# Moving the shared-expert activation ahead of the previous group's output stage, with two HS buffers, in a fused attention and mixture-of-experts kernel

## The edit

The eight-tile tail of the previous group is now emitted after the two Silu activations (into HS) and the two VectorE multiplies (in HS) of the shared expert, and no longer before them. As the tail still reads the previous group's HS, there are two buffers: even groups use HS, odd groups the first half of Vsb, the buffer of the attention's V, which lies idle in the feed-forward groups. The waits for both buffers are kept apart.

```diff
+            gp_ = (4 * seg + r) % 2
+            HSg = HS if gp_ == 0 else Vsb[:, 0:2, :]
...
                     ca[(nm, k)] = em("tensor", mk_a(), waits=xr + wf + bw(bn), inc="sp")
 
-            if pending_tail[0] is not None:
-                pending_tail[0]()
-                pending_tail[0] = None
-
             cs_ = {}
             for k in range(2):
                 bn = "A%d" % k
-                cs_[k] = em("scalar", lambda s, k=k: s.activation(
-                    out=HS[:, k, :], in_=pA[:, k, :], func=AF.Silu),
-                    waits=[("sp", ca[("a1", k)])] + ([state["hs_free"]] if k == 0 else []),
-                    inc="sa")
+                sw = [("sp", ca[("a1", k)])]
+                if k == 0:
+                    sw.append(state["hs_free2"][gp_])
+                    if gp_ == 1:
+                        sw.append(state.get("vsb_attn_done"))
+                cs_[k] = em("scalar", lambda s, k=k, HSg=HSg: s.activation(
+                    out=HSg[:, k, :], in_=pA[:, k, :], func=AF.Silu),
+                    waits=sw, inc="sa")
                 bank[bn] = ("sa", cs_[k])
             ch = {}
             for k in range(2):
                 bn = "B%d" % k
-                ch[k] = em("vector", lambda v, k=k: v.tensor_tensor(
-                    HS[:, k, :], HS[:, k, :], pB[:, k, :], op=ALU.mult),
+                ch[k] = em("vector", lambda v, k=k, HSg=HSg: v.tensor_tensor(
+                    HSg[:, k, :], HSg[:, k, :], pB[:, k, :], op=ALU.mult),
                     waits=[("sa", cs_[k]), ("sp", ca[("a2", k)])], inc="sv")
                 bank[bn] = ("sv", ch[k])
+
+            if pending_tail[0] is not None:
+                pending_tail[0]()
+                pending_tail[0] = None
...
-                                    ops.append((HS[:, k, 128 * q:128 * (q + 1)],
+                                    ops.append((HSg[:, k, 128 * q:128 * (q + 1)],
...
-                state["hs_free"] = ("sp", fin_last)
+                state["hs_free2"][gp_] = ("sp", fin_last)
```

More of the change, by code:

```diff
@@ L291, in build_nc @@
             "ofm_ready": {},
-            "ofm_free": None, "hp_free": None, "hs_free": None,
+            "ofm_free": None, "hp_free": None,
+            "hs_free2": {0: None, 1: None}, "vsb_attn_done": None,
             "gt_free": None, "zrt_free": None, "gtm_free": None,
@@ L482, in v_batch @@
                                ("sb", sb_done), ("sg", sg_done)] + bw(bn), inc="sp")
-                evw = [("sp", cv)] + ([state["vsb_free"]] if q4 == 0 else [])
+                evw = [("sp", cv)] + ([state["vsb_free"],
+                                       state["hs_free2"][1]] if q4 == 0 else [])
                 ev = em("scalar", lambda s, q4=q4, bn=bn: s.activation(
@@ L628, in do_av @@
                     state["vsb_free"] = ("sp", cavo)
+                    if hp == 7:
+                        state["vsb_attn_done"] = ("sp", cavo)
                 return cne, cno
@@ L817, in ffn_group, with tail @@
                 ln_pump()
-            def tail(seg=seg, r=r, chp_last=chp_last, ch=ch):
+            def tail(seg=seg, r=r, chp_last=chp_last, ch=ch, HSg=HSg, gp_=gp_):
                 fin_last = None
```

## The computation

```python
xn = layernorm(x)                                   # over the 1024 channels
# attention, causal, 16 heads of 64, on tokens 0, 4, 8, ... of each 2048 segment
x = x + scatter(mha(xn[every 4th token], w_in, b_in, w_out, b_out))
# feed-forward on all tokens, added to the same x
shared = (silu(xn @ ws1) * (xn @ ws2)) @ ws3         # inner width 256
g = top6_renormalised(softmax(xn @ wr))              # 8 experts, weights per token
h = silu(xn @ w1[e]) * (xn @ w2[e])                  # inner width 128, all 8 experts
routed = sum_e g[e] * (h[e] @ w3[e])
x = x + shared + routed
```

## Baseline

| what | value |
| --- | --- |
| time, median of 2 runs | 974.22 us (971.54 to 976.9) |
| the profiled execution's own time | 974.24 us |
| its span, slowest core | 972.6 us |
| spans of the eight cores | 962.1 to 972.6 us |
| granted TensorE clock, share of full speed | 0.868 to 0.876 |
| TensorE matmul busy | 744.7 us, 77% |
| ScalarE busy | 285.7 us, 29% |
| VectorE busy | 265.0 us, 27% |
| DMA, software queue / hardware queue, share of 16 engines | 24.8% / 10.2% |

### Profiler output for the unedited kernel

How to read it: one execution, slowest core, us unless ns; L and a number is a source line. 1 busy time by engine, 2 the same in 40 slices (tenths; PEclk the granted TensorE clock), 3 DMA queues, 4 the chain that set the end, 5 groups by cost and what they waited for, 6 DMA issues and landing times.

```text
span 972.6 us, 12094 instructions; the slowest of 8 cores (962.1 to 972.6 us)
## 1 busy us (share of the span) xinstructions
PE 744.7 (77%) x4192; PEld 337.3 (35%) x4192; DVE 265.0 (27%) x564; ACT 285.7 (29%) x476; POOL 95.9 (10%) x133
## 2 busy tenths in 40 slices
PE   1174647673999798888877978878999689789784
PEld 1122333343444333333323434334343234234332
DVE  2314331332330152044035024223310350330220
ACT  1223223230111352263244255332112441421211
POOL 4101112201001100200200200000011002002002
PEclk9996668675999988888989987878999799799897
DMA  6914657494004410810730630000025305304307
GB/s 98 162 44 66 106 69 87 55 141 66 1 1 84 132 44 9 199 53 1 144 97 19 131 107 23 1 2 1 1 41 122 98 1 116 101 1 94 80 7 167
DMA packets 48842, 67.40 MB, mean 69 GB/s; under 512 B 20880, under 2 KB 22928, under 8 KB 48784
## 3 DMA queue, kind: packets, MB, share of 16 engines
q0 software_dynamic: 34960, 33.06, 24.8%
q1 hardware_dynamic: 13824, 33.56, 10.2%
HBM read 66.11 MB, written 16.78 MB: 85 GB/s over the span
## 4 chain that ended last, share of the span: by engine, by line
PE 53%; DMA 16%; ACT 12%; DVE 9%; issue 7%; POOL 1%; DVEq 0%; ACTq 0%; SPq 0%; POOLq 0%
PE pA L781 8%; PE pB L781 6%; PE pQ L843 6%; PE pK L843 6%; DMA WinNat<-x 6%; PE pA L432 5%; PE pA L726 4%; DMA XF<-x 3%; PE pA L448 3%; PE pB L726 3%; DVE st_s L315 3%; DMA out<-WinNat 2%; DMA WinNat<-w_in 2%; DVE HP L802 2%; PE ptT L211 2%
## 5 line engine op out<-in xcount | busy, mean ns | idle before, releaser
L781 PE MATMUL pA<-XN,W 128*128 128x512 bf16 x512 | 135.5, 425 | 49.5 <-ACT s1e L798 33.9
L781 PE MATMUL pB<-XN,W 128*128 128x512 bf16 x512 | 115.7, 379 | 0.0
L781 PEld LDWEIGHTS pA<-XN,W 128*128 128x128 bf16 x512 | 52.5, 107 | 124.1 <-issue 82.2
L866 POOL DMA_DIRECT2D osb<-x x32 | 27.2, 850 | 606.6 <-ACT osb L861 604.2
L211 PE MATMUL ptT<-ident,WinNat 128*128 128x128 bf16 x256 | 29.6, 297 | 64.8 <-DMA WinNat<-w_in 27.9
L781 PEld LDWEIGHTS pB<-XN,W 128*128 128x128 bf16 x512 | 50.1, 98 | 60.4
L802 DVE TENSOR_TENSOR HP<-s1e,pB 128x1024 bf16<-128x1024 bf16 x32 | 39.1, 1222 | 103.9 <-PE pB L781 80.0
L748 DVE TENSOR_TENSOR HS<-HS,pB 128x512 bf16<-128x512 bf16 x16 | 10.5, 685 | 197.7 <-ACT HS L740 188.9
L843 PE MATMUL pQ<-W,HP 128*128 128x512 bf16 x256 | 63.6, 393 | 0.0
L843 PE MATMUL pK<-W,HP 128*128 128x512 bf16 x256 | 60.7, 380 | 0.0
L798 ACT ACTIVATE s1e<-pA 128x1024 bf16<-128x1024 f32 x32 | 32.8, 1024 | 90.0 <-PE pA L781 89.8
(11 more groups left out here) (138 smaller groups left out, 938.7 us busy)
## 6 DMA issues: line engine op xcount, KB each, us to landing
XF<-x SPq DMA_DIRECT2D x32, 512.0 KB, 4.2
osb<-x POOLq DMA_DIRECT2D x32, 256.0 KB, 4.3
out<-osb SPq DMA_DIRECT2D x32, 256.0 KB, 3.8
WinNat<-x POOLq DMA_DIRECT2D x32, 256.0 KB, 5.1
out<-WinNat SPq DMA_DIRECT2D x32, 256.0 KB, 3.2
WinNat<-w_in POOLq DMA_DIRECT2D x24, 256.0 KB, 5.3
W<-w POOLq DMA_DIRECT2D x16, 256.0 KB, 7.0
W<-w POOLq DMA_DIRECT2D x1, 2048.0 KB, 21.1
```

The costliest lines, as they stand in the source:

```text
L781: ins = t.matmul(bview[bn], Wx[:, e, ci, :], XN[:, rb, ci, :], start=(ci == 0), stop=(ci == CI - 1))
L866: em("gpsimd", lambda g, seg=seg, r=r, q=q, Hh=Hh, dst=dst: g.dma_start(out=dst, in_=xv[seg, r, q][:, 512 * Hh:512 * (Hh + 1)], accum_op=A ...
```

## Measured

The edit saved 0.57% of the run time.

The changed kernel takes 972.43 us in the median (31 runs), the kernel before 977.04 us (30 runs). The ratio is 0.9943, with a 95% interval of 0.9927 to 0.9959: 0.57%, or about 5.6 us, faster. The medians count every run, the ratios, here and in the experiments, leave out the few slow ones (4 of 31 and 1 of 30 here) in which the cores of one die showed a lower granted clock and the time was some per cent longer.

A forecast was written before the change was run, and what follows sets the result against it. The prediction took TensorE to be held by its waits, at five places by s1e behind the late XF load. It summed 974.2 - 3.65 (wait) - 1 (clock) = 969.6 us, predicting 970 us, range 964 to 976.

The forecast's parts named there:

- All six waits: Between a tail and the first pair of experts, TensorE's 15.6 us of waiting for bank A would go, table loads unchanged.
- the next wait: At five places, TensorE would wait longer for s1e before the second pair, taking back some 12 of the 15.6 us.
- The last boundary: Where no token tile is left to normalise, the gain would be free: 3.65 us of waiting, plus an estimated 1 us.
- The size, 4.65 us: At the last boundary, 3.65 us of waiting and an estimated 1 us of clock, both taken off 974.2 us.
- the term that was too small: At the last boundary, less idle time before 16 matmuls would make the clock fall less, for an estimated 1 us.
- The feared loss: Longer stands before the second pair cost 1.5 us at each of five places, giving about 978 us; slower at 1%.
- The added wait: Before the second pair, TensorE would stand until 501 all the same, 10.2 us in place of 7.29 at one boundary.

## Afterwards

### Why the prediction was right

The change took away 15.6 us of waiting and made the kernel about 5.6 us faster, as forecast in kind and nearly in size. The whole gain comes from the last boundary between two feed-forward groups (with the new order there alone the ratio is 0.9936, with it everywhere 0.9943); at the five others the freed time went into a longer wait for a load that the change does not touch.

- **All six waits of TensorE for the shared expert's Silu would go, with no table load more: right.** They were 15.6 us in all, and are at 0 in the changed kernel's trace. The activations were moved into a stretch in which ScalarE waits for TensorE anyway: at the last boundary they end 5.07 us before the first eviction of the tail has its input. ScalarE has 52 table loads in the trace before and 52 after. The Trainium skill (ScalarE: Activation LUTs, What ACT_TABLE_LOAD costs) gives 1283 ns for a table load and a further 1380 ns of drain. The trace agrees with the first (1.28 us) and shows no second: before, the load at 903.07 us was followed by the activation at 904.37.

- **At five of the six places the time would be taken back by the next wait: right, and this is the main cause of the small result.** There a layer-norm piece stands between the tail and the first pair of experts. SyncE issues the XF load of that piece behind the tail's last stores, and ScalarE and VectorE hold the first pair's work behind that tile's statistics. So TensorE starts the first pair earlier and then stands before the second, where it needs the bank that the first pair's activation (s1e) frees: the wait for s1e went from 33.9 to 59.4 us. With the new order at those five places alone the kernel took 978.25 us, ratio 1.001 (0.9985 to 1.0036) to before. That the XF load's place in SyncE's queue is what takes the gain is shown from both sides. With the load issued one layer-norm piece earlier and the old order kept, the kernel took 941.1 us, ratio 0.9623. With the new order on top of that it took 927.73 us, ratio 0.9477: about 14 us for the same move that is worth 5.6 us behind the late load. The Trainium skill (Perfetto Trace Analysis, Tensor Engine Instruction) says that ScalarE and VectorE are strict FIFO. By that rule the s1e activation must wait for the statistics ahead of it, and the trace agrees: at one boundary after the change ScalarE is idle for 11.98 us, until 498.71 us, though the first pair's matmuls into bank A ended at 487.51.

- **The last boundary would give the gain: right.** No token tile is left to normalise there. With the new order there alone the kernel took 971.97 us, ratio 0.9936 (0.9912 to 0.9961), the whole of the gain. The last group went from 87.2 to 81.3 us in the median of the eight cores.

- **The size, 4.65 us: near, and the term that was too small is the clock.** The prediction put 3.65 us on the wait and 1 us on the clock. The wait was right: in the median of the cores the first pair began 0.3 us behind the gate-weight transposes (the last work before it), before 4.0. The clock was worth more: from the start of the first pair to that of the second it is 7.55 us in place of 9.2, so about 1.7 us, and 2.7 us on the profiled core (16 matmuls in 3.63 in place of 6.31 us). The estimate had compared these 6.31 us with matmuls that ran at the lower clock for part of the time too (5.29 and 5.30), and not with undisturbed ones (3.62 us). Wait and clock together make 5.5 us of the last group's 5.9: the second pair begins 7.9 us behind the transposes in place of 13.35. The forecast time, 970 us, was also counted from 974.2 us for the kernel before, which took 977.04 us in the median of 30 runs.

- **The feared loss did not come.** The prediction feared that a longer stand before the second pair would cost more clock, up to 1.5 us at each of five places. (It named 978 us for that case with the last gain gone too; its own terms, 974.2 and five times 1.5, give 981.7.) On the profiled core the 16 matmuls behind that stand took 30.4 us over the five places before and 27.6 us after, with stands of 4 to 7 us before and 9 to 13 after. Over the eight cores, counted from the first matmul into bank A to the first into bank B, it is 29.5 us in the median before (27.5 to 30.3) and 28.5 after (26.7 to 30.7), which is no difference clear of the scatter; undisturbed it would be 17.3. The clock had fallen in the shorter stands as well: in the 4 us stretch in which those matmuls began the granted clock was 0.50 to 0.57 before, and 0.50 to 0.57 after.

- **The added wait was longer than the one removed, which the prediction had not foreseen, and that is not a loss.** It had let the stand at one boundary grow from 7.29 us by the 2.9 us of the wait removed there, to 10.2, and the five places by some 12 us. That one measured 13.04 us, and the wait for s1e grew by 25.5 us, 24.1 of them at the five places. There 12.0 us is the wait for the Silu itself. Another 4.6 us is the step that was left out: with that wait gone the first pair, too, runs at the higher clock and so ends earlier (5 times 3.62 us in place of 3.61, 4.90, 5.30, 3.61 and 5.29). A further 6.3 us is this execution's: from the tail's last eviction to the statistics of the new tile it took 63.0 us over the five places, before 56.7, and in the median of the eight cores 59.8, before 59.3. The 1.2 us that remain are not accounted for. The second pair begins when it did before: 17.15, 20.7, 19.4, 17.55 and 19.45 us behind the transposes in the median of the cores, before 17.3, 20.8, 19.9, 17.7 and 19.2.

### What to carry to other kernels

When a wait of the busiest engine is to be removed, look up what it waits for next, and follow that back to its first instruction: if the series does not contain what was moved, the time is only handed on, here at five of six places. A load that is issued from the same in-order queue as stores inherits their wait; issuing it one stage ahead was worth 3.8% here, over six times the change under study, and made the change itself worth about 14 us in place of 5.6 (few runs; 9 to 20 by the intervals). A long matmul series behind a stand can also be slower for a few us, so count a removed stand with the matmuls behind it, measured against undisturbed ones.

### What the runs showed of the hardware

- A stand of TensorE can cost more than its length. Behind 4 us of near idleness the granted clock was 0.50, the lower of the two levels (1.2 and 2.4 GHz), for the next 4 us, and 16 matmuls took 6.31 us in place of 3.62. Before the first pair of experts, waits of 1.93 us were followed by 16 matmuls in 3.61 us on the profiled core of the kernel before, and waits of 2.34 to 2.94 us by 4.90 to 5.30 us. Before the second pair, stands of 9 to 13 us (after the change) were followed by 5.05 to 5.84 us and stands of 4 to 7 us (before it) by 5.29 to 6.52, so twice the stand did not cost more clock.
- The same XF load of 512 KB landed after 4.00 us in one execution and after 6.12 us in another at the same boundary, behind the same stores in SyncE's queue; what it shared the engines with was not tried.
